# Scores of two heads side by side, a projection from two products, and a new order of VectorE's maxima and low halves

### What is the reference?

```python
def _L0_xattn_ref(x, context, Wq, Wk, Wv, Wo, bo):      # 8 batches, 8 heads of 64
    q = (x @ Wq).reshape(B, N, NUM_HEADS, HEAD_DIM).transpose(0, 2, 1, 3)        # N = 512
    k = (context @ Wk).reshape(B, M, NUM_HEADS, HEAD_DIM).transpose(0, 2, 1, 3)  # M = 1024
    v = (context @ Wv).reshape(B, M, NUM_HEADS, HEAD_DIM).transpose(0, 2, 1, 3)
    attn = jax.nn.softmax(jnp.einsum('bhnd,bhmd->bhnm', q, k) * scale, axis=-1)
    out = jnp.einsum('bhnm,bhmd->bhnd', attn, v)
    return out.transpose(0, 2, 1, 3).reshape(B, N, INNER) @ Wo + bo
...
x = x + jnp.tanh(g_xattn[0]) * _L0_xattn_ref(_layernorm(x, axis=-1), ctx_1024, ...)
x = x + jnp.tanh(g_ffn[0]) * _L0_ffn_ref(_layernorm(x, axis=-1), ...)   # 8 experts, top 2, with a capacity
```

### What does the change do?

Scores are made for two heads at once, in even units: q and k of a pair of heads lie one head in partitions 0 to 63 and the other in 64 to 127, high and low parts in tiles of their own. A pair of units is three products of 64 rows for either head, in two column halves, the two heads alternating. The copies of q and k into stacked form go away. The product of both low parts is no longer formed. The order of units becomes head a, head b of the same tokens. Both score buffers must have been read before a pair begins. The projection forms two products where it formed three. The probabilities get four buffers, the reciprocal and the scaling go by pairs, JOBS is laid out anew, and VectorE takes the first low half of a turned head between the two maxima of a pair.

```diff
@@ JOBS
+    0: [("v", 0, 3), ("w", 1, 0)],
+    1: [("w", 1, 1)],
+    2: [("k", 1, 0)],
+    3: [("v", 1, 0)],
+    4: [("k", 1, 1), ("q", 1, 0)],
...
@@ make_scores
-                until(pe, exp_done, at(b, UNITS, u - 1))
-                for part in (q_h, q_l):
+                until(pe, exp_done, at(b, UNITS, u))
+                for n, (st, mv) in enumerate(((q_h, k_h), (q_h, k_l), (q_l, k_h))):
                     for half in range(2):
                         cols = slice(half * 512, (half + 1) * 512)
-                        last = nc.tensor.matmul(scores[:, u % 2, cols],
-                                                part[:, buf, ab, q * P:(q + 1) * P],
-                                                k_st[:, buf, ab, cols],
-                                                start=part is q_h, stop=part is q_l)
-                last.then_inc(scores_done, 1)
+                        for ab in range(2):
+                            head = slice(ab * DH, (ab + 1) * DH)
+                            last = nc.tensor.matmul(scores[:, ab, cols], st[head, buf, toks],
+                                                    mv[head, buf, cols], start=n == 0, stop=n == 2)
+                            if n == 2 and half == 1:
+                                last.then_inc(scores_done, 1)
@@ do_job, w
-                        last = passes(bank[:, 0:D], (ot_h[:, h, toks], ot_l[:, h, toks]),
-                                      (wo_h[:, head, :], wo_l[:, head, :]), h == 0, h == H // 2 - 1)
+                        nc.tensor.matmul(bank[:, 0:D], ot_h[:, h, toks], wo_h[:, head, :],
+                                         start=h == 0, stop=False)
+                        last = nc.tensor.matmul(bank[:, 0:D], ot_x[:, h, toks], wo_x[:, head, :],
+                                                start=False, stop=h == H // 2 - 1)
@@ TensorE, run
-                    if body.own:
+                    if body.own and u % 2 == 0:
                         make_scores(body, u)
+                    if body.prev if u < 2 else body.own:
+                        turn(body, u - 2)
                     for what, c in jobs:
...
-                    if body.prev if u < 2 else body.own:
-                        turn(body, u - 2)
@@ ScalarE, drain
                 if kind == "q":
-                    for ab in range(2):
-                        for half in range(2):
-                            last = nc.scalar.activation(q_h[half * DH:(half + 1) * DH, i % 2, ab, :],
-                                                        bank[ab * DH:(ab + 1) * DH, :], ACT.Copy,
-                                                        scale=SCALE)
+                    last = nc.scalar.activation(q_h[:, i % 2, :], bank, ACT.Copy, scale=SCALE)
                 if kind == "k":
-                    for ab in range(2):
-
-                        head = slice(ab * DH, (ab + 1) * DH)
-                        last = hi(k_st[head, i % 2, ab, j * 512:(j + 1) * 512], bank[head, :])
+                    last = hi(k_h[:, i % 2, j * 512:(j + 1) * 512], bank)
                 if kind == "o":
...
+                    hi(ot_x[0:DH, h % 4, toks], bank[0:DH, 0:2 * P])
+                    last = hi(ot_h[:, h % 4, toks], bank[:, 0:2 * P])
@@ VectorE, run (after the drains of the unit before)
+                    if body.own and u % 2 == 0:
+                        highest(b, u)
+                    if turns and u % 2 == 0:
+                        low_turned(b, u - 2, 0)
+                    if body.own and u % 2 == 0:
+                        highest(b, u + 1)
...
+                    if body.own and u % 2 == 1:
+
+                        k = (u - 1) % 4
+                        v.wait_ge(exp_done, at(b, UNITS, u + 1))
+                        nc.vector.reciprocal(row_rec[:, k:k + 2], row_sum[:, k:k + 2])\
+                            .then_inc(rec_done, 1)
```

More of the change, by code:

```diff
@@ L70 @@
 JOBS = {
[7 rows of a table removed]
+    0: [("v", 0, 3), ("w", 1, 0)],
[3 more added lines that the diff above has]
+    4: [("k", 1, 1), ("q", 1, 0)],
+    5: [("w", 1, 2)],
+    7: [("w", 1, 3)],
+    8: [("v", 1, 1)],
+    9: [("v", 1, 2)],
+    10: [("k", 2, 0)],
+    11: [("k", 2, 1)],
+    12: [("v", 1, 3), ("q", 2, 0)],
+    14: [("h", 0, 0), ("h", 1, 0)],
+    16: [("w", 0, 0), ("w", 0, 1)],
+    18: [("q", 3, 0)],
+    19: [("l", 0, 0)],
+    20: [("k", 3, 0), ("w", 0, 2)],
+    22: [("k", 3, 1)],
+    23: [("x", 0, 0), ("x", 1, 0)],
+    24: [("w", 0, 3), ("q", 0, 0)],
+    26: [("v", 0, 0)],
+    27: [("r", 0, 0)],
+    28: [("k", 0, 0), ("k", 0, 1)],
+    29: [("v", 0, 1)],
+    31: [("v", 0, 2)],
 }
@@ L82 @@
 CONSTS = 16
-NEXT_FROM = 24
-END_STEPS = 27
+NEXT_FROM = 23
+SLOT_OF = {job: u for u, jobs in JOBS.items() for job in jobs}
+END_STEPS = 29
 class Body:
@@ L97, in __init__ @@
             mine = []
-            if u % 2 == 1 and (prev if u < 5 else own):
-                mine.append(("o", ((u - 5) % UNITS) // 2, 0))
+            if u % 4 in (1, 2) and (prev if u < 5 else own):
+                mine.append(("o", ((u - 5) // 4 * 2 + u % 4 - 1) % (2 * H), 0))
             for job in JOBS.get(u, []):
@@ L124, in place @@
     def place(self, job):
-        if job[0] != "x" and (job[1] > 0 or job == ("v", 0, 3)):
+        if SLOT_OF[job] < NEXT_FROM:
             return self.where[job]
@@ L181, in build @@
         wo_h = tile(attn, "wo_h", [P, H, D], F32R)
[L182 to L185, removed]
+        wo_x = tile(attn, "wo_x", [P, H, D], F32R)
+        k_h = tile(attn, "k_h", [P, 2, M], F32R)
+        k_l = tile(attn, "k_l", [P, 2, M], F32R)
+        q_h = tile(attn, "q_h", [P, 2, N], F32R)
+        q_l = tile(attn, "q_l", [P, 2, N], F32R)
+        ot_h = tile(attn, "ot_h", [P, H // 2, N], F32R)
         ctx_raw = tile(attn, "ctx_raw", [P, KC, M // 2])
@@ L198, in build @@
         v_hl = tile(attn, "v_hl", [P, KT, H, P], F32R)
-        probs = tile(attn, "probs", [P, 2, M])
+        probs = tile(attn, "probs", [P, 4, M])
         pt_h = tile(attn, "pt_h", [P, 2, KT, 2 * P], F32R)
         pt_l = tile(attn, "pt_l", [P, 2, KT, 2 * P], F32R)
[L202 to L206, removed]
+        ot_x = tile(attn, "ot_x", [P, H // 2, N], F32R)
+        neg_max = tile(attn, "neg_max", [P, 4])
+        row_sum = tile(attn, "row_sum", [P, 4])
+        row_rec = tile(attn, "row_rec", [P, 4])
         earlier = tile(attn, "earlier", [P, P], BF16)
@@ L502, in run @@
                 elif body.own:
-                    wait_filled(sp, body, body.where[("k", 3, 1)])
+                    wait_filled(sp, body, max(body.where[job] for job in
+                                              (("q", 3, 0), ("k", 3, 1), ("v", 1, 3))))
                     alone(sp)
@@ L672, in run @@
                 for u in range(len(body.steps)):
-                    if body.own if u > 1 else body.prev:
-                        k = u % 2
-                        pool.wait_ge(rec_done, at(b, UNITS, u - 1))
+                    if u % 2 == 0 and (body.own if u > 0 else body.prev):
+                        pool.wait_ge(rec_done, at(b, UNITS // 2, u // 2))
                         alone(pool)
-                        nc.gpsimd.tensor_scalar(probs[:, k, :], probs[:, k, :], row_rec[:, k:k + 1],
-                                                1.0, ALU.mult, ALU.mult).then_inc(scaled, 1)
+                        for n in (u - 2, u - 1):
+                            k = n % 4
+                            nc.gpsimd.tensor_scalar(probs[:, k, :], probs[:, k, :],
+                                                    row_rec[:, k:k + 1], 1.0,
+                                                    ALU.mult, ALU.mult).then_inc(scaled, 1)
                     if body is FIRST and u == 3:
@@ L692, in run @@
                             normalise(1, b - 1, x_sum, rows)
-                        if body.own and 27 <= u < 27 + QT:
-                            for k in range(2):
-                                scatter(b - 1, 2 * (u - 27) + k)
+                        if body.own and u in (29, 30):
+                            for k in range(QT):
+                                scatter(b - 1, QT * (u - 29) + k)
                         if u == UNITS - 1:
@@ L712, in run @@
                             normalise(0, b + 1, x_in, x_in)
-                        if u == 20:
+                        if u == 24:
                             if body.own:
-                                wait_filled(pool, body, body.where[("k", 3, 1)])
+                                wait_filled(pool, body, max(body.where[job] for job in
+                                                            (("k", 3, 1), ("v", 1, 3))))
                             split_ctx(b + 1, 0)
-                        if u == 23:
+                        if u == 26:
                             split_ctx(b + 1, 1)
@@ L789, in make_scores @@
             def make_scores(body, u):
[L790 to L795, removed]
-                until(pe, exp_done, at(b, UNITS, u - 1))
```

(148 more changed lines are left out.)

1 line of the change is left out of this document (removed), and 7 rows, old and new, of the table JOBS.

### What does the profiler show before the change?

The page is one execution under the profiler, slowest core; times in us unless marked ns, Lnnn a source line. Parts: engine busy times, 40 slices in busy tenths (PEclk is TensorE's granted clock), DMA queues, the critical chain, the costliest instruction groups (busy, mean ns, idle before and its releaser), DMA issues. The chain is left out here.

```text
span 1913.0 us, 38524 instructions
## 1 busy us (share of the span) xinstructions
PE 1749.2 (91%) x12942; PEld 1629.6 (85%) x12943; DVE 1396.8 (73%) x2955; ACT 1124.2 (59%) x2259; POOL 686.6 (36%) x619
## 2 busy tenths in 40 slices
PE   5899998998998998998998999559999999999998
PEld 4788887987887887887887888459999999999998
DVE  5888888888898888889898888655545645555443
ACT  4767656666766666666776776334545545445443
POOL 3352344344244245244343433423332322333232
PEclk9999999999999999999999999779999999999999
DMA  6100001001011001000000002233133132231211
GB/s 180 34 12 12 23 24 35 23 23 35 12 34 35 12 23 40 18 23 31 16 23 28 18 23 76 91 104 98 30 100 94 28 99 62 61 98 28 33 28 28
DMA packets 65148, 85.88 MB, mean 45 GB/s; under 512 B 7208, under 2 KB 53800, under 8 KB 65008
## 3 DMA queue, kind: packets, MB, share of 16 engines
q1 hardware_dynamic: 47680, 64.08, 10.6%
q0 software_dynamic: 15984, 18.82, 5.6%
q10 hardware_dynamic: 1344, 1.20, 0.2%
HBM read 54.59 MB, written 29.48 MB: 44 GB/s over the span
## 5 line engine op out<-in xcount | busy, mean ns | idle before, releaser
L678 POOL TENSOR_SCALAR probs<-probs,row_rec 128x1024 f32<-128x1024 f32 x256 | 287.7, 1124 | 704.4 <-DVE row_rec L1501 673.9
L1036 ACT ACTIVATE pt_h<-turned 128x512 fp32r<-128x512 f32 x512 | 279.8, 597 | 199.1 <-PE turned L814 194.7
L1207 DVE TENSOR_TENSOR pt_l<-turned,pt_h 128x512 fp32r<-128x512 f32 x512 | 333.6, 684 | 78.4 <-ACT pt_h L1036 76.2
L1491 DVE TENSOR_REDUCE neg_max<-scores 128x1 f32<-128x1024 f32 x256 | 310.9, 1214 | 2.0 <-PE scores L801 1.9
L1120 ACT ACTIVATE probs<-scores,neg_max 128x1024 f32<-128x1024 f32 x256 | 287.2, 1122 | 3.4 <-DVE neg_max L1491 2.4
L814 PE MATMUL turned<-ident,probs 128*128 128x128 f32 x2048 | 272.6, 277 | 10.8 <-POOL probs L678 6.0
L915 PE MATMUL ring<-pt_h,v_hl 128*128 128x256 f32 x1024 | 254.0, 286 | 24.3 <-DVE q_l L1404 9.2
L1658 DVE TENSOR_TENSOR act_f<-ffn,silu 128x256 f32<-128x256 f32 x288 | 122.1, 424 | 193.1 <-ACT silu L1161 180.1
L814 PEld LDWEIGHTS turned<-ident,probs 128*128 128x128 f32 x2048 | 235.3, 143 | 23.5 <-POOL probs L678 10.2
L915 PE MATMUL ring<-pt_l,v_hl 128*128 128x256 f32 x1024 | 251.4, 284 | 0.0
L1161 ACT ACTIVATE silu<-ffn 128x256 f32<-128x256 f32 x288 | 110.4, 383 | 220.3 <-PE ffn L781 212.4
(11 more groups left out here) (219 smaller groups left out, 4514.6 us busy)
## 6 DMA issues: line engine op xcount, KB each, us to landing
w_raw<-w_t SPq DMA_DIRECT2D x16, 1024.0 KB, 8.4
e_rows<-lists SPq DMA_DIRECT2D x37, 260.0 KB, 2.7
ctx_raw<-ctx_t SPq DMA_DIRECT2D x16, 512.0 KB, 3.8
wg_raw<-wg_t SPq DMA_DIRECT2D x8, 1024.0 KB, 8.3
lists<-rows SPq DMA_DIRECT2D x8, 520.0 KB, 7.9
x_in<-x SPq DMA_DIRECT2D x8, 512.0 KB, 3.5
x_sum<-x SPq DMA_DIRECT2D x8, 512.0 KB, 3.5
out<-x_sum SPq DMA_DIRECT2D x8, 512.0 KB, 3.0
```

The lines of the kernel that those rows point to most:

```text
L678: nc.gpsimd.tensor_scalar(probs[:, k, :], probs[:, k, :], row_rec[:, k:k + 1], 1.0, ALU.mult, ALU.mult).then_inc(scaled, 1)
L1036: return nc.scalar.activation(dst, src, ACT.Copy)
L1207: return nc.vector.tensor_tensor(dst, src, hi_part.bitcast(F32), ALU.subtract)
L1491: nc.vector.tensor_reduce(neg_max[:, k:k + 1], scores[:, k, :].rearrange("p (a c) -> p a c", a=2), AX.XY, ALU.max, negate=True).then_inc(n ...
```

### How fast was the old version?

| | |
|---|---|
| measured, median of three | 1911.17 us |
| profiled execution | 1914.74 us, span 1913.0 us |
| busy in the span | TensorE 1749.2 us (91%), VectorE 1396.8 us (73%), ScalarE 1124.2 us (59%), GpSimd 686.6 us (36%) |
| stretch 200 to 1000 us (attention alone), busy | TensorE 740.09 us, VectorE 691.67 us, ScalarE 538.99 us |
| stretch 1300 to 1913 us (experts) | TensorE 596.56 us of 613 us |
| score products with the high q from 303.2 to 996.0 us | 300, two to a unit |

### What did the forecast say?

The prediction took TensorE as the limit in attention, VectorE close behind: 100 to 130 us saved on scores and projection, a fourth to a half lost to waits, about 70 us left, giving 1840 us, range 1790 to 1900 us.

### Faster or slower?

Change in run time: -3.8%.

The changed kernel takes 1841.2 us (median of four runs, 1839.95 to 1841.77) where the kernel before took 1913.99 us beside it: ratio 0.962, 95% interval 0.9597 to 0.9643, so 73 us less. The profiled execution's span is 1839.4 us.

The account below looks back on a forecast made before the run.

Parts of the forecast that it names:

- TensorE's saving: Attention stage: scores 70 to 100 us less, projection 31 us less by dropping 4 of 12 matmuls; about 100 to 130 us.
- the loss: Score chain and jobs: a fourth to a half of TensorE's saving lost to waits for exponentials and drains, about 70 us left.
- the relief of VectorE and ScalarE: Drains of q and k: VectorE loses 110 us and doesn't become the limit; ScalarE loses as many copies, gains small ones.
- The overlap of the scores: Scores: 64-row matmuls on opposite array halves run together, so a pair takes 1.4 to 1.65 us against 2.2 before.
- The strongest rival: Scores: 64-row matmuls don't overlap in float32r, 2.8 us a pair against 2.2; about 1980 us; slower by over 0.5% 0.14.

### Why was the prediction right in its time and wrong in its reason?

**The time.** 1840 us was forecast with 1790 to 1900 us as the range, and 1841.2 us was measured. The reason given for it was TensorE's shorter work, less what new waits take back. The runs show another one, so that the two times agree within 2 us is luck: 85 us for the drains were left out of the sum, TensorE's saving was counted at 100 to 130 us where it was worth 41 beside the short drains, and the loss came to 54 us. Together that is 72 us, near the 70 us of the forecast.

**The main cause: the drains of q and k.** Before, a job of q was drained by four operations on ScalarE and then four on VectorE over 64 partitions each, 2.40 and 2.79 us in series, a job of k by two and two; after, it is one operation over 128 partitions on either engine, about 0.61 and 0.68 us. These drains alone made short took the kernel before from 1916.69 to 1831.41 us, ratio 0.956: 85 us, more than the 73 us of the whole change. (Both heads of a pair read the same q there, so it is a measure and not a version to use.) With the drains cut up again in the changed kernel, as many operations as before, it took 2012.98 us, 172 us more. So without its short drains the change is a loss of 99 us.

How the 85 us came about is known in part. With the same number of matmuls TensorE was idle 48 us less (163.8 to 115.7 us) and busy 38 us less (1749.2 to 1711.1 us); its granted clock over the span was 0.973 before and 0.986 with the short drains. Of the idle time before, 30.4 us were put down to the low part of q. How much came through the clock, through ScalarE or VectorE, and through q or k was not separated.

**The step that failed: the relief of VectorE and ScalarE was counted at nothing.** The prediction sized VectorE's part well, 110 us (measured: q from 88.1 to 21.9 us, k from 88.1 to 43.9), and then only said that VectorE would not take over as the limit. In its place the runs show 85 us for the short drains alone. It read the two busy shares of TensorE and VectorE, 181.86 and 173.60 us of 200, and took the fuller engine as the one that sets the pace. But the engines pass work round in a loop: in the trace of before, ScalarE and then VectorE drain a q for 5.2 us, and the low half, the next maximum and TensorE's next job start only behind it, although VectorE has idle time elsewhere. The trace had it: 1.17 us of TensorE's idle time before one product with v were put down to the low part of q.

**TensorE's saving: roughly sized, and worth little by itself.** It was forecast as 70 to 100 us for the scores and 31 for the projection. By the starts a pair of scores went from 2.06 to 1.59 us, 60 us in all; the forecast stretched two slower starts (0.55 us for two) over all eight. The kernel before with one score matmul in four and one product of the projection in three left out, an estimated 90 us by their starts, took 1896.57 us, 20 us less; its TensorE was idle 44.5 us more, and at a lower granted clock (0.959 against 0.973 over the span). Beside the short drains the same matmuls were worth 41 us. In the changed kernel a third product put back into the projection, an estimated 31 us, cost 13 us.

**The overlap of the scores: right.** Matmuls of 64 rows on opposite halves of the array run at once: twelve of 512 columns in 1.59 us, 0.265 us for two, and one of 128 rows followed another in 0.23 us before. The Trainium skill, "TensorE: Matmul & The Clock Gate", Part 3, states that matmuls whose tiles lie in distinct row groups run concurrently; the trace agrees. The strongest rival, 1980 us without overlap, falls with it. Written one head after the other, with the pair at 2.16 us, the kernel took 1910.24 us in a single run: in the new order, losing about half of the overlap costs 69 us.

**What was lost, and where.** The prediction expected a fourth to a half of 100 to 130 us to be lost while scores wait for both exponentials of the pair before and jobs for the drains. Before the scores, 3.5 us were put down to the exponentials (12.9 before), and 10.9 us show no releaser (6.8 before). In its place the transposes wait for the low halves, 37.1 us in place of 4.6, and the old waits for the low part of q are gone. All in all the new order of units and jobs, with what else the change brings, gives back 54 us: short drains and as many matmuls left out, in the old order, took 1787.28 us. (That kernel too is a measure and not a version to use: both heads of a pair read the same q, and products are left out.) Of the 54 us, 10 are the place of the low half between the two maxima: with it after both, 1830.83 us were measured, and the wait of the transposes was 27.1 us. What the rest is made of, the pairs, the table of jobs or the added copy of o on ScalarE, stays open.

### What carries over to other kernels?

Here three engines were each busy over two thirds of a stretch and passed work round, and the fullest one did not set the pace alone. In such a kernel, look for the longest run of operations that engines do one after the other for a single buffer, here 2.40 and 2.79 us for one q against a unit of 4.6 us, and shorten that first. Price a saving by the wait that it ends, not by the busy share of its engine, and leave each part of the work out alone and both together: 85 us for the short drains alone and 20 for the fewer matmuls alone, 126 together. A forecast that meets its time has not shown its reason.

### What did the runs show of the hardware that was not expected?

- Matmuls of 64 rows in opposite halves started out of the order of the program, where heads are told apart by operands and the program's order: with all six of the first head of a pair written ahead of the second's, the second head's first started at 704.63 us and the first head's later ones at 704.85, 705.09 and 705.31 us. Between 704.85 and 705.43 us the starts followed each other by 0.11 to 0.13 us, half of the 0.23 us of matmuls of 128 rows. The Trainium skill, "TensorE: Matmul & The Clock Gate", Part 3, "What overlaps and what doesn't", states that matmuls start and end in the order of the program; these records differ, and the measurement decides here.
- Splitting an operation by partitions saves nothing on either engine: 512 columns took VectorE 687, 688 and 683 to 686 ns on 32, 64 and 128 partitions, and ScalarE 584, 588 and 595 to 607 ns. The Trainium skill, "DVE: scalar operands, raw-bit mode, write accounting and state across instructions", in its opening section, states that one instruction of VectorE works in lockstep across all 128 partitions; VectorE's three times agree.
